# VectorE splits g^T earlier in each turn of a recurrence and mixture-of-experts kernel

**Profiler page.** How to read it: one execution, slowest core, us unless ns; L and a number is a source line. 1 busy time by engine, 2 the same in 40 slices (tenths; PEclk the granted TensorE clock), 3 DMA queues, 4 the chain that set the end, 5 groups by cost and what they waited for, 6 DMA issues and landing times.

```text
span 1297.1 us, 20888 instructions
## 1 busy us (share of the span) xinstructions
PE 1046.4 (81%) x6015; PEld 961.4 (74%) x6016; DVE 874.2 (67%) x1045; ACT 505.6 (39%) x767; POOL 565.8 (44%) x408
## 2 busy tenths in 40 slices
PE   1066788889969999988815999998869999999950
PEld 0056788889859889878714899997769899999840
DVE  7979999994857867696762778774854744224740
ACT  3113344243235544454442343423134644334741
POOL 7746554551024677666651345320022443434432
PEclk9998798899999999999966999999898999999975
DMA  5401101110257554464736011001257877445873
GB/s 189 155 25 40 46 29 48 50 49 25 111 181 225 128 104 83 82 184 110 189 55 223 33 58 49 34 33 49 85 173 218 227 199 207 90 87 141 249 218 41
DMA packets 49828, 146.62 MB, mean 113 GB/s; under 512 B 7248, under 2 KB 7248, under 8 KB 49744
## 3 DMA queue, kind: packets, MB, share of 16 engines
q1 hardware_dynamic: 28368, 93.19, 20.5%
q0 software_dynamic: 21376, 52.44, 20.2%
HBM read 106.02 MB, written 39.58 MB: 112 GB/s over the span
## 4 chain that ended last, share of the span: by engine, by line
PE 48%; DVE 23%; DMA 10%; issue 10%; ACT 4%; POOL 3%; ACTq 1%; DVEq 1%; POOLq 0%; SPq 0%
PE h L1143 9%; PE h L1144 9%; PE h L1145 9%; DMA out_x<-yb,slot_i 6%; PE Y L1163 5%; DVE bwd L733 5%; PE Y L1160 4%; PE Y L1159 4%; DMA x_d<-yb,slot_i 4%; DVE fwd L732 4%; DVE rec L745 3%; PE GT L1151 2%; PE XT L1134 2%; PE XT L1174 2%; PE LG L1131 2%
## 5 line engine op out<-in xcount | busy, mean ns | idle before, releaser
L1143 PE MATMUL h<-w_hi,xTh 128*128 128x352 f32 x1112 | 384.0, 345 | 42.1 <-DVE xTl L762 19.4
L1144 PE MATMUL h<-w_lo,xTh 128*128 128x352 f32 x1112 | 370.9, 334 | 0.0
L1145 PE MATMUL h<-w_hi,xTl 128*128 128x352 f32 x1112 | 369.3, 332 | 0.0
L1143 PEld LDWEIGHTS h<-w_hi,xTh 128*128 128x128 f32 x1112 | 220.7, 198 | 47.2 <-DVE xTl L762 21.5
L1144 PEld LDWEIGHTS h<-w_lo,xTh 128*128 128x128 f32 x1112 | 220.9, 199 | 0.0
L1145 PEld LDWEIGHTS h<-w_hi,xTl 128*128 128x128 f32 x1112 | 220.0, 198 | 0.0
L428 POOL DMA_INDIRECT bTs<-base_d,slot_i x84 | 100.0, 1191 | 222.2 <-DVE slot_i L968 163.4
L770 DVE TENSOR_TENSOR gTl<-GT,gTh 128x384 fp32r<-128x384 f32 x148 | 82.3, 556 | 141.9 <-ACT gTh L522 140.1
L1159 PE MATMUL Y<-w_hi,gTh 128*128 128x512 f32 x417 | 165.3, 396 | 10.5 <-ACT gTh L522 10.5
L1160 PE MATMUL Y<-w_lo,gTh 128*128 128x512 f32 x417 | 164.9, 396 | 0.0
L1163 PE MATMUL Y<-w_hi,gTl 128*128 128x512 f32 x417 | 124.1, 407 | 37.6 <-DVE gTl L770 37.6
(11 more groups left out here) (163 smaller groups left out, 1629.3 us busy)
## 6 DMA issues: line engine op xcount, KB each, us to landing
xacc_raw<-in_wts SPq DMA_DIRECT2D x60, 704.0 KB, 6.1
xacc_raw<-in_wts SPq DMA_DIRECT2D x30, 768.0 KB, 6.0
kb<-in_kt POOLq DMA_DIRECT2D x32, 256.0 KB, 3.0
base_d<-yb SPq DMA_DIRECT2D x32, 256.0 KB, 2.0
xacc_raw<-in_x SPq DMA_DIRECT2D x16, 256.0 KB, 6.6
x_d<-xacc_raw SPq DMA_DIRECT2D x16, 256.0 KB, 2.1
xacc_raw<-x_d SPq DMA_DIRECT2D x16, 256.0 KB, 9.5
out_x<-xacc_raw SPq DMA_DIRECT2D x16, 256.0 KB, 2.4
```

Of the source, the lines that this page charges most:

```text
L1143: nc.tensor.matmul(ps_[par][:, 0:F], hi, w_hi[:, at:at + F], start=(c == 0), stop=False)
L1144: nc.tensor.matmul(ps_[par][:, 0:F], hi, w_lo[:, at:at + F], start=False, stop=False)
L1145: last = nc.tensor.matmul(ps_[par][:, 0:F], lo, w_hi[:, at:at + F], start=False, stop=(c == C - 1))
```

**Starting point.**

| | before |
|---|---|
| time, median of 3 runs | 1304.24 us |
| profiled execution | 1299.13 us, span 1297.1 us |
| TensorE matmul busy | 1046.4 us (81%) |
| VectorE busy | 874.2 us (67%) |
| ScalarE busy | 505.6 us (39%) |
| GpSimd busy | 565.8 us (44%) |
| mean granted TensorE clock | 0.928 |

**Computes.**

```python
# x: (4, 512, 512); k = v = fside: (4, 512, 512)
ek = exp(min(k, 30)); ekv = ek * v; euk = exp(min(u + k, 30))
num = scan(ekv) + reverse_scan(ekv) - ekv + euk * v
den = scan(ek) + reverse_scan(ek) - ek + euk
base = sigmoid(x) * num / max(den, 1e-8) * (0.8 + 0.2 * tf)
# layer 0: 8 experts, layer 1: 14 experts, top 2, inner size 352
y = sum over the chosen experts of w_e * (silu(base @ W1_e) * (base @ W3_e)) @ W2_e
z = shared experts (two of inner size 352)
x = x + y + z
```

**Patch.** VectorE's `split_g`, which waits for ScalarE's copy gTh and then subtracts it from the transposed g, is issued ahead of the recurrence's parts and of `finish` in a turn, and ahead of the `mid` parts in a slot. No other engine's program is touched.

```diff
                     if h > 0 and h % 2 == 0:
                         add_shared(l, h // 2 - 1)
+                    split_g(h + U[l])
                     wkv_point(h, 0)
                     for t in range(2, NT):
                         if finish_in[t] == h:
                             finish(l, t)
-                    split_g(h + U[l])
                     wkv_point(h, 1)
...
                     if gate_of:
                         gate(s + (u0 + 1), 1 - par)
+                    split_g(s + u0)
                     for part in mid:
                         wkv_part(n, w_par, q, part)
-                    split_g(s + u0)
                     if x_of:
                         split_slot(l, s + 3, 1 - par)
```

**After the run.** The kernel now needs 2.9% more time.

The changed kernel takes 1341.72 us (median of 4 runs, 1337.31 to 1343.88) against 1304.86 us for the kernel before (4 runs, 1296.48 to 1307.72): a ratio of 1.0294, 95% interval 1.0253 to 1.0334. Every ratio in this document is of fast runs; a run over 1.5% above the fastest of its kernel counts as slow and is left out of it. The profiled execution of the changed kernel took 1343.88 us (span 1341.9), the longest of its runs, and that of before 1299.13 us (span 1297.1). So the two traces differ by 44.8 us, where the medians differ by 36.9, and the stages of the traces add up to 8 us more than the medians show.

What follows compares the result with a forecast made beforehand. The prediction took VectorE to bound layer 0's turns (65.71 of 70 us busy), with TensorE busy 98.92 of 100 us in layer 1. It summed 1304 + 25 + 2 + 7 - 5 = 1333, less overlapping waits: 1331 us, range 1304 to 1349.

Steps and rivals of the forecast that it cites:

- Layer 0's turns: Layer 0's odd turns: VectorE waits for ScalarE's g^T copy, 3.1 us each; eight turns (7 to 21) +25 us, turn 1 about +2.
- Layer 1's turns: Layer 1, one turn in six: x^T split ends 2 to 3 us later than TensorE needs it; +7 us over the layer.
- Layer 0's slots: Slot stage of layer 0: TensorE's 14.4 us wait for g^T's low half goes, scatter-adds pace later slots; -5 us.
- The way to the other side: ScalarE's late copy itself pulled forward: odd turns cost about 1 us each, slots give back 14.4 us; near 1298 us.

**Why the direction was right and the sizes were not.**

The prediction said slower, 1331 us (1304 to 1349); it was 1341.72 us. A rise of 27 us was forecast and one of 36.9 measured. A turn here is one tile of 128 tokens through one shared expert, 32 in each layer; a slot is 128 gathered tokens through one routed expert; the split is VectorE's subtraction that makes the low half of g^T.

The main cause of the loss is that VectorE, which works its queue in order, now meets its wait for ScalarE's copy of g^T in front of work that it could have done meanwhile, in the turns in which the copy stands behind ScalarE's exponentials (12 in layer 0, 7 in layer 1). With only those 19 of the 64 turns put back to the old order, and everything else changed, the kernel took 1301.99 us, a ratio of 1.0011 to before; the changed kernel's is 1.0294.

**Layer 0's turns: +25 us and +2 us forecast, 21.2 us in the traces.** The mechanism was as said: the copy of an odd turn ends late, VectorE's wait for it grows, and its wait for GpSimd's clamp behind it vanishes. The forecast took 3.1 us per odd turn. From turn 7 to turn 21 the span grew by 17.1 us, or 2.4 us for each of 7 pairs of turns. VectorE's idle time, the stretch less its busy time, went from 7.5 to 29.1 us, which is 3.1 us per pair. That this term came out to the digit is partly luck: the wait for the copy was 4.0 us on average and not 3.5, against 0.7 before and not 0.46, and the clamp's wait had been 0.2 us per pair and not 0.5.

What was missing is that VectorE's busy time fell, from 119.14 to 114.75 us. Some 0.6 us of it is one split that lies in the stretch before and not after; the rest is 0.5 us per pair for the same instructions. It is a sum of both signs: seven subtractions for x^T's low half took 11.0 us before and 4.8 after, while seven forward scans of the exponentials took 10.8 us before and 16.0 after. One such subtraction took 1.57 us before (at 194.01 us) while GpSimd's product of 2.18 us ran, and 0.69 us after (at 200.66), when GpSimd had ended its own. The two rows coincide; contention between the engines was not isolated. The mean granted clock of the stretch also fell, from 0.91 to 0.83, and TensorE's matmuls took 114.87 us in place of 111.58; whether that cost time here, where VectorE has the less slack, was not isolated.

**Layer 1's turns: +7 us forecast, 17.1 us in the traces over equal work.** This is the step that failed most. The forecast took VectorE's slack (67% busy) to absorb the wait but in one turn of six. Two things were left out.

First, the copy is late in one turn of three. In the turns that were counted (5, 11 and 17) TensorE waited 6.3 us in all, about 1.0 for the finished (normalised) tile, which its routing matmuls need, and 1.1 for x^T's low half in each: close to the 7 us. But in turns 2, 8 and 14 VectorE's wait grew from 2.1 to 4.1 us too, and its late recurrence parts pushed the finished tile of the turn behind, for which TensorE waited 1.58 us each time, 4.7 us in all:

```profile
773.21 1.04 PE L1131 MATMUL LG<-gw,bTs 128*128 128x28 f32 x8 [1.58 <-DVE bTs L756]
...
790.15 1.05 PE L1131 MATMUL LG<-gw,bTs 128*128 128x28 f32 x8 [0.97 <-DVE bTs L756]
...
793.11 0.43 PE L1143 MATMUL h<-w_hi,xTh 128*128 128x352 f32 x1 [1.11 <-DVE xTl L762]
```

With the finished tile put ahead of the wait, TensorE's waits for it fell from 7.7 to 1.0 us and those for x^T rose from 3.3 to 8.1, and the stage stayed 13.6 us above before. So most of the delay is in VectorE's recurrence parts and shows at whichever result TensorE needs first.

Second, the clock. Before, TensorE was all but gapless there and the granted clock was 1.00, its 2.4 GHz level. After, over the same 1071 matmuls, TensorE's time outside matmuls rose from 1.9 to 11.7 us (9.8 more), and the busy time of its matmuls from 172.49 to 179.74 us (7.3 more), with a mean granted clock of 0.96. The two make the 17.1 us. The lower clock lies in three short stretches behind such waits (mean 0.57 from 775 to 779 us, 0.64 from 823.6 to 827.2, 0.50 from 888 to 894); behind the others it stayed at 1.00. The forecast priced the stalls and not the slower matmuls after them. The Trainium skill, "TensorE: Matmul & The Clock Gate", section "What's actually happening", describes two levels, 1.2 GHz when idle and 2.4 GHz when busy; the trace agrees: after the 3.13 us wait that ends at 201.41 us in layer 0 the matmuls of the up projection started 0.29 us apart at a granted clock of 0.50, and from about 205 us on 0.16 to 0.17 us apart at 1.00.

**Layer 0's slots: -5 us forecast, nothing gained.** The wait of 14.4 us for g^T's low half was removed, as said, but with the slots alone changed the kernel took 1305.20 us, a ratio of 1.0021 (0.999 to 1.0051). The forecast kept 5 of the 14.4 us and gave up the rest to the scatter-adds. What it left out is that in the slots TensorE then waited 15.8 us, 11 times, for x^T's low half, which now comes behind the wait and the recurrence's part. In the two traces of before and after the stage is 6.7 us longer over equal work; with the turns alone changed it was 9.8 us shorter in one trace, with a time of 1327.55 us for the kernel. Such a stage of single traces wanders by more than the term that was forecast, and whether the slots' order costs more after changed turns than after unchanged ones stays open.

The forecast's 6 us too much in layer 0's turns made up for part of what it lacked in layer 1's turns and in the slots; that the total came as near as 11 us owes something to that.

**The way to the other side**, a kernel near 1298 us, asked for ScalarE's copy to come earlier by itself. It did not: the wait in layer 0's odd turns from 7 on was 3.8 to 4.3 us. When the copy was made early by moving the exponentials behind it, the changed kernel took 1299.61 us (ratio 0.9993). That move is also worth something alone: on the kernel before it gave 1290.34 us (four runs from 1277.14 to 1298.88; ratio 0.9872). So by this pair the new order costs 1.2% with an early copy and 2.9% with a late one. In the traces of the two kernels with an early copy the turns take the same time whichever order VectorE has (172.54 and 172.55 us in layer 1), so what makes up the 1.2% stays open.

**What to carry to other kernels.**

Moving an instruction forward in an in-order queue moves its wait forward too: ask when its operand is ready in each kind of turn, not on average, and what stood ahead of it to fill the time. Here 45 of 64 turns and all slots took the new order at no cost that could be measured, and 19 turns made the loss. Before moving the consumer, look at what the producer has in its own queue ahead of the result: here a table load and two exponentials, and moving those without VectorE's change gave a gain (ratio 0.9872). Count every turn in which the copy is late, and not only those where the longest wait is seen: a delay of VectorE showed at TensorE one turn behind. On a stage where TensorE has no gaps, price the slower matmuls after a stall too: here they were 7.3 of 17.1 us.

**What the runs showed of the hardware.**

- A load of ScalarE's table took 1.28 us ahead of 27 of the 32 exponentials of line 486, in front of whatever waits behind it: the load at 189.72 us ends at 191.00, and the exponential starts at 191.02. The Trainium skill, "ScalarE: Activation LUTs", section "What ACT_TABLE_LOAD costs", has 1283 ns for the load, which this trace matches (1283 ns in all 27 loads of that line before), and 1380 ns of draining beside it, 2.66 us together. In these rows the engine went from the end of one function (189.71 us) to the start of the next in about 1.3 us, so here the measurement is about half the page's sum.
- The time of VectorE's instructions of one kind differed between the two orders: over turns 7 to 21 of layer 0 seven x^T subtractions took 11.0 us before and 4.8 after, and seven forward scans of the exponentials 10.8 and 16.0. What ran beside them differed too; the cause was not isolated.
- With nine waits of TensorE of 1.0 to 1.6 us each in a stretch of 191 us, its mean granted clock was 0.96, against 1.00 before, and its matmuls took 7.3 us longer beside 9.8 us more outside them.
